# Feed-forward loop of a four-block model on one Trainium2 core: next batch's state turned first on TensorE, its statistics first on VectorE, its shift taken two batches ahead

## The chip, the cores and the metric

The kernel runs on one core of a Trainium2 chip. A core has five engines with a queue of instructions each: TensorE (PE: matrix products and transposes, with its weight loads, PEld, listed apart), VectorE (DVE), ScalarE (ACT), GpSimd (POOL) and SyncE (SP, which issues the transfers). The engines run side by side and wait for each other by semaphores; within one queue the instructions run in order. The metric is the time of one execution on the device in microseconds (us), the median of several runs.

## The reference, cut to what matters

Eight sequences of 512 tokens with 128 features go through a first pair of blocks (a state-space scan and a two-layer local-attention transformer) and a second pair (a gated product of multi-layer perceptrons, and attention with a mixture of experts). The change touches the second half of each of the transformer's two layers, the feed-forward part:

```python
def shift_token(t):                       # the second 64 features come from the token before
    t1, t2 = jnp.split(t, 2, axis=-1)
    t2 = jnp.pad(t2, ((0, 0), (1, 0), (0, 0)))[:, :-1]
    return jnp.concatenate([t1, t2], axis=-1)

x = x + o @ wo                            # the attention's result
h = shift_token(x)
mu = h.mean(-1, keepdims=True); var = h.var(-1, keepdims=True)
h = (h - mu) / jnp.sqrt(var + 1e-05) * lg + lb
h = h @ w1 + b1                           # 128 -> 2 x 341
a, g = jnp.split(h, 2, axis=-1)
x = x + (a * jax.nn.gelu(g, approximate=False)) @ w2 + b2     # 341 -> 128
```

## The kernel before

The state is held with the features in the 128 partitions and all 8 x 512 tokens along the free side (`state`). Each of the two layers has an attention stage, a meeting of all engines (`meet`), the feed-forward stage, and another meeting. The feed-forward stage is a loop over the `NB` = 8 batches of 512 tokens; the hidden width of 341 is cut into `FT` = 3 tiles. All engines but SyncE have a loop of their own over the same batches, written out by hand, and the order in each queue is the order of the code; nothing reorders it. Semaphores with a count per batch (`f_shifted_ready`, `f_h_turned`, `aggr_done`, ...) tie the loops together. The last batch is written out behind the loop on PE, DVE and ACT, since nothing comes after it.

For one batch the steps are:

- `shift_h` (DVE, L1474 and L1475): two copies write the shifted state to `f_h`, one for each half of the features. The first waits until PE has turned the previous `f_h`, as there is only one `f_h`.
- `turn_h` (PE, L2093): four transposes of `f_h` into bank 0, so that the tokens lie in the partitions. It waits until the normalisation before has read bank 0.
- `statistics` and `aggregate` (DVE, L1480 and L1486): mean and variance of each token, four instructions each.
- POOL (L796, L798): variance plus epsilon, and its power of -1/2 (the rstd).
- `normed` (DVE, L1494): four instructions read bank 0 and write the normalised `f_hn`.
- `turn_normed` (PE, L2100): four transposes of `f_hn` into bank 1, which ACT copies to `f_hnT` (L1104).
- For each of the three tiles PE makes two up products (L2107 for the linear half, L2108 for the gate), ACT takes Gelu of the gate (L1110), and DVE multiplies both (L1505). The banks of tile 0 are used again by tile 2, so the third pair of products waits for the first L1505.
- PE adds up three down products (L2117) in bank 6, and DVE adds them to the state (L1512, the residual).

The steps from the shift to the second transposes are done one batch ahead: while batch b goes through its products, batch b+1 is shifted, turned, normalised and turned back. In PE's queue the next batch's `turn_h` stands behind the first pair of up products, and `turn_normed` stands ahead of the third down product. In DVE's queue the next batch's shift and statistics come first, the aggregation behind the first L1505 and the normalisation behind the second.

Of the kernel before, what the change touches and what calls it, by code (L numbers as in the profile page):

```python
# [27 lines left out]
NB, SEQ = 8, 512  # L28
# [47 lines left out]
def build(nc, I, out):  # L76
    with ExitStack() as ctx:
# [1178 lines left out]
        def _(dve):  # L1256
# [131 lines left out]
            for l in range(LAYERS):  # L1388
# [82 lines left out]
                def shift_h(it, b, n):  # L1471

                    dve.wait_ge(f_h_turned.sem, f_h_turned.at(it, n))
                    dve.tensor_copy(f_h[0:HD], state[0:HD, bass.ds((b + n) * SEQ, SEQ)])  # L1474
                    dve.tensor_copy(f_h[HD:P, 1:SEQ], state[HD:P, bass.ds((b + n) * SEQ, SEQ - 1)]).then_inc(f_shifted_ready.sem, 1)  # L1475

                def statistics(it, n):
                    dve.wait_ge(f_h_turned.sem, f_h_turned.at(it, n + 1))
                    for m in range(MT):
                        ins = dve.bn_stats(f_stats[:, m], bank[0][:, m * P:(m + 1) * P])  # L1480
                    ins.then_inc(stats_done.sem, 1)

                def aggregate(it, n):
                    wait_alone(dve, stats_done.sem, stats_done.at(it, n + 1))
                    for m in range(MT):
                        ins = dve.bn_aggr(f_mv[:, m], f_stats[:, m])  # L1486
                    ins.then_inc(aggr_done.sem, 1)

                def normed(it, n):
                    dve.wait_ge(aggr_done.sem, aggr_done.at(it, n + 1))  # L1490
                    dve.wait_ge(rstd_done.sem, rstd_done.at(it, n + 1))
                    dve.wait_ge(norm_turned.sem, norm_turned.at(it, n))
                    for m in range(MT):
                        ins = dve.tensor_scalar(f_hn[:, m], bank[0][:, m * P:(m + 1) * P], f_mv[:, m, 0:1], f_rstd[:, m:m + 1], ALU.subtract, ALU.mult)  # L1494
                    ins.then_inc(f_normed.sem, 1)

                def ffn(b, it, nxt):
                    if nxt:
                        shift_h(it, b, 1)
                        statistics(it, 1)  # L1500
                    for j in range(FT):
                        dve.wait_ge(gelu_done.sem, gelu_done.at(it, j + 1))
                        if j == 0:
                            dve.wait_ge(f_down_filled.sem, f_down_filled.at(it, 0))
                        dve.scalar_tensor_tensor(out=f_act[:, j], in0=bank[2 + 2 * (j % 2)][:, :], scalar=b1s[:, j:j + 1], in1=f_gelu[:, j % 2],  # L1505
                                                 op0=ALU.add, op1=ALU.mult).then_inc(f_act_done.sem, 1)
                        if j == 0 and nxt:
                            aggregate(it, 1)
                        if j == 1 and nxt:
                            normed(it, 1)  # L1510
                    dve.wait_ge(f_down_filled.sem, f_down_filled.at(it, 1))
                    dve.scalar_tensor_tensor(out=batch(state, b), in0=bank[6][:, :], scalar=lcol[:, 2 * FT:2 * FT + 1], in1=batch(state, b),  # L1512
                                             op0=ALU.add, op1=ALU.add).then_inc(f_added.sem, 1)

                it_first = l * NB
                shift_h(it_first, 0, 0)
                statistics(it_first, 0)
                aggregate(it_first, 0)
                normed(it_first, 0)
                with dve.Fori(0, NB - 1) as b:  # L1520
                    ffn(b, dve.snap(l * NB + b), True)
                it_last = l * NB + NB - 1
                ffn(NB - 1, it_last, False)
                meet(dve, "dve", l * 3 + 2)

            dve.tensor_copy(n1b_wide, cols[:, R_N1B:R_N1B + 1].to_broadcast([P, P]))
# [330 lines left out]
        def _(pe):  # L1857
# [142 lines left out]
            for l in range(LAYERS):  # L2000
# [100 lines left out]
                    ins.then_inc(norm_turned.sem, 1)  # L2101

                def ffn(b, it, nxt):
                    pe.wait_ge(norm_turned_copied.sem, norm_turned_copied.at(it, 1))
                    for j in range(FT):
                        pe.wait_ge(f_act_done.sem, f_act_done.at(it, j - 1))
                        pe.matmul(bank[2 + 2 * (j % 2)][:, :], w1s[:, 0, j * P:(j + 1) * P], f_hnT, start=True, stop=True)  # L2107
                        pe.matmul(bank[3 + 2 * (j % 2)][:, :], w1s[:, 1, j * P:(j + 1) * P], f_hnT, start=True, stop=True).then_inc(up_filled.sem, 1)  # L2108
                        if j == 0 and nxt:
                            turn_h(it, 1)  # L2110
                    for j in range(FT):
                        pe.wait_ge(f_act_done.sem, f_act_done.at(it, j + 1))
                        if j == 0:
                            pe.wait_ge(f_added.sem, f_added.at(it, 0))
                        if j == FT - 1 and nxt:
                            turn_normed(it, 1)
                        ins = pe.matmul(bank[6][:, :], w2[:, j], f_act[:, j], start=(j == 0), stop=(j == FT - 1))  # L2117
                    ins.then_inc(f_down_filled.sem, 1)
# [244 lines left out]
```

## Time and profile before

| | us |
|---|---|
| median of three runs | 1579.92 (1578.38 to 1580.11) |
| profiled execution, its own time | 1582.34 |
| its span in the trace | 1580.6 |
| first feed-forward stage | 440.9 to 527.7 |
| second feed-forward stage | 931.9 to 1017.7 |

The profiled execution gives the duration of each instruction and what its engine waited for; its own time is a little over its span, as a launch has something around the first and last instruction. The stages' limits are the start of the first and the end of the last instruction of the feed-forward loop on DVE. Over the whole span PE is busy 92%, DVE 78%, ACT 56% and POOL 61%, but these are means over stages with different limits: in the feed-forward stages POOL does only the rstd, two small instructions per batch.

### The profile page before, as it was taken

The numbers are of one execution on the slowest core, as the hardware profiler recorded it, in microseconds if no ns is written. First come the engines' busy times: TensorE is split into PE (matmuls) and PEld (weight loads), VectorE is DVE, ScalarE is ACT, GpSimd is POOL, SyncE is SP. The second block draws the span as 40 slices with busy tenths as digits, with TensorE's granted clock in tenths as the row PEclk, the third lists the DMA queues.
The fourth block names the chain that finished last, engine by engine and source line by source line (L and its number), as shares of the span: only waits on it lengthen the run. The fifth ranks groups of instructions, "written<-read, shape, count | busy, mean of one in ns | idle before, by whom it ended". The sixth has DMA issues, their size and how long they took to land. (4 is left out here: it accounts for less than half of the span.)

```text
span 1580.6 us, 31856 instructions
## 1 busy us (share of the span) xinstructions
PE 1458.2 (92%) x10076; PEld 904.4 (57%) x10076; DVE 1236.5 (78%) x2719; ACT 887.1 (56%) x2111; POOL 966.6 (61%) x1021
## 2 busy tenths in 40 slices
PE   4799999999979699999999979899999998899995
PEld 2366666666634256666666644455556566676764
DVE  5699999999946389999999966556666778888864
ACT  3678777787722277877778742323333444344443
POOL 5699999999811379999999931124323454443510
PEclk9899999999979799999999989989999999999998
DMA  5011110110110010111111041000000000000001
GB/s 146 14 25 25 30 29 21 30 23 18 24 55 0 20 32 22 31 23 23 23 30 30 21 120 49 0 1 1 0 0 0 0 1 1 1 1 0 0 1 53
DMA packets 35676, 36.52 MB, mean 23 GB/s; under 512 B 6207, under 2 KB 25750, under 8 KB 35606
## 3 DMA queue, kind: packets, MB, share of 16 engines
q1 hardware_dynamic: 35524, 35.62, 8.9%
q8 instruction: 37, 0.61, 0.2%
q14 instruction: 33, 0.27, 0.1%
q10 hardware_dynamic: 82, 0.02, 0.0%
HBM read 14.66 MB, written 2.10 MB: 11 GB/s over the span
## 5 line engine op out<-in xcount | busy, mean ns | idle before, releaser
L1060 ACT ACTIVATE scratch<-bank,big,scratch 128x128 f32<-128x128 f32 x512 | 229.8, 462 | 35.7 <-DVE big L1409 35.7
L680 POOL TENSOR_TENSOR scratch<-scratch,pow_half 128x8 f32<-128x8 f32 x128 | 212.1, 1657 | 11.6 <-POOL scratch L676 2.0
L982 ACT ACTIVATE scratch<-bank 128x512 f32<-128x512 f32 x192 | 114.9, 599 | 123.3 <-PE bank L1898 103.8
L765 POOL TENSOR_TENSOR big<-big 128x512 f32 (+1 forms) x128 | 163.9, 1281 | 8.5 <-DVE big L1427 8.2
L1227 ACT ACTIVATE scratch<-bank,scratch 128x512 f32<-128x512 f32 x128 | 82.0, 685 | 136.9 <-PE bank L2299 115.4
L1420 DVE TENSOR_TENSOR_SCAN big<-big,bank 128x512 f32<-128x512 f32 x128 | 155.5, 1215 | 2.3
L1893 PE MATMUL bank<-scratch 128*128 128x512 f32 x256 | 141.1, 635 | 15.3 <-DMA scratch<-in_L_ffn_w 8.6
L2299 PEld LDWEIGHTS bank<-scratch 128*128 128x128 f32 x1024 | 124.1, 194 | 29.8 <-issue 23.4
L1956 PE MATMUL bank<-big,scratch 128*128 (+1 forms) x256 | 132.7, 601 | 0.0
L2044 PE MATMUL bank<-big,scratch 128*128 (+1 forms) x256 | 131.2, 595 | 0.0
L2299 PE MATMUL bank<-scratch 128*128 128x128 f32 x1024 | 125.4, 278 | 5.1 <-DVE rot_raw L1786 3.2
L2290 PE MATMUL bank<-scratch 128*128 128x512 f32 x256 | 121.4, 607 | 3.5 <-ACT scratch L1227 2.2
L1413 DVE SCALAR_TENSOR_TENSOR bank<-bank,scratch,big 128x512 f32<-128x512 f32 x128 | 96.5, 754 | 29.1 <-PE bank L1956 29.1
L1786 DVE SCALAR_TENSOR_TENSOR rot_raw<-bank,scratch,rot_raw 128x128 f32<-128x128 f32 x256 | 71.4, 342 | 46.8 <-PE bank L2299 45.4
L1060 ACT ACTIVATION_READ_ACCUMULATOR scratch<-bank,big,scratch 128x1 f32 x512 | 106.5, 208 | 0.0
L1907 PEld LDWEIGHTS bank<-ident,scratch 128*128 128x128 f32 x512 | 62.8, 143 | 75.2 <-issue 33.3
L1291 DVE TENSOR_REDUCE scratch<-scratch 128x8 f32<-128x512 f32 x128 | 87.0, 680 | 17.3 <-ACT scratch L971 16.0
L1427 DVE SCALAR_TENSOR_TENSOR big<-bank,scratch,big 128x512 f32<-128x512 f32 x128 | 96.1, 751 | 2.4
L1407 DVE TENSOR_REDUCE bank<-bank 128x4 f32<-128x512 f32 x128 | 88.7, 693 | 10.2 <-PE bank L2038 5.4
L805 POOL TENSOR_SCALAR scratch<-scratch 128x4 f32<-128x4 f32 x32 | 6.2, 193 | 139.0 <-DVE scratch L1559 138.4
L971 ACT ACTIVATE scratch<-bank 128x512 f32<-128x512 f32 x128 | 76.8, 601 | 25.3 <-PE bank L1893 25.3
L1143 ACT ACTIVATE scratch<-bank,scratch 128x512 f32<-128x512 f32 x92 | 63.2, 687 | 48.5 <-PE bank L2162 48.5
(252 smaller groups left out, 3447.2 us busy)
## 6 DMA issues: line engine op xcount, KB each, us to landing
scratch<-scratch SPq DMA_DIRECT2D x112, 128.0 KB, 2.3
big<-in_L_attn_x SPq DMA_DIRECT2D x16, 256.0 KB, 4.5
scratch<-in_L_attn_W SPq DMA_DIRECT2D x4, 512.0 KB
scratch<-big SPq DMA_DIRECT2D x16, 128.0 KB, 2.2
out<-scratch SPq DMA_DIRECT2D x4, 512.0 KB, 3.2
scratch<-big SPq DMA_DIRECT2D x16, 127.8 KB, 2.3
scratch<-in_L_ffn_wqkv SPq DMA_DIRECT2D x2, 768.0 KB
scratch<-in_L_attn_h_w SPq DMA_DIRECT2D x4, 256.0 KB
```

The source lines that it names most:

```text
L680: pool.tensor_tensor(rnorm[:, m % 2, h8], sumsq_c[:, h8], pow_half[:, 0:HEADS], ALU.pow).then_inc(rnorm_done.sem, 1)
L765: pool.tensor_tensor(batch(y_all, b), batch(y_all, b), ch[:, s % 2], ALU.add).then_inc(y_added.sem, 1)
L982: ins = act.activation(out_ap, in_ap, ACT.Copy)
L1060: ins = act.activation(probs[:, eo, r], bank[4 + eo][:, r * KEYS:(r + 1) * KEYS], ACT.Exp, scale=rnorm[:, m % 2, HEADS + h:HEADS + h + 1], ...
L1413: dve.scalar_tensor_tensor(out=bank[6][:, :], in0=bank[6][:, :], scalar=abc[:, 1, s:s + 1], in1=batch(u_all, b), op0=ALU.add, op1=ALU.mult ...
L1420: dve.tensor_tensor_scan(hs, abar[:, s % 2], bank[6][:, :], 0.0, ALU.mult, ALU.add).then_inc(scan_done.sem, 1)
L1427: dve.scalar_tensor_tensor(out=ch[:, s % 2], in0=bank[7][:, :], scalar=abc[:, 2, s:s + 1], in1=hs, op0=ALU.add, op1=ALU.mult).then_inc(sca ...
L1893: pe.matmul(bank[w][:, :], hpad[:, WIN + t * P:WIN + (t + 1) * P], wqkv[:, w], start=True, stop=True).then_inc(proj_filled.sem, 1)
L1956: pe.matmul(bank[6][:, :], wbc[:, 0, s % NSH], xt0[:, at], start=True, stop=True).then_inc(scan_b_filled.sem, 1)
L2044: pe.matmul(bank[7][:, :], wbc[:, 1, s], batch(xt0, b), start=True, stop=True).then_inc(scan_c_filled.sem, 1)
L2290: pe.matmul(bank[2 + n % 4][:, :], m_up[:, e, f * P:(f + 1) * P], e_zT[:, h], start=True, stop=True).then_inc(e_up_filled.sem, 1)
L2299: ins = pe.matmul(bank[6 + x % 2][:, i * P:(i + 1) * P], e_hid[:, x % 2, f, i * P:(i + 1) * P], m_dn[:, x, f], start=(f == 0), stop=(f == 1))
```

## The change

In PE's loop the four transposes of the next batch's shifted state move from behind the first pair of up products to the head of the turn, ahead of the wait for ACT's copy. In DVE's loop a turn now begins with the next batch's statistics and, right behind them, their aggregation; after these comes the shift, and it is the shift of the batch after the next. So `f_h` for the next batch is already there when a turn begins. The shift of the second batch moves ahead of the loop, between the first aggregation and the first normalisation. DVE's loop has one turn less, and two turns are written out behind it, the first of them without a shift. No instruction is added or dropped: each batch still has one shift, one pair of transposes, one of everything. ACT, POOL and SP are as before.

```diff
--- before.py
+++ after.py
@@ -1494,18 +1494,18 @@
                         ins = dve.tensor_scalar(f_hn[:, m], bank[0][:, m * P:(m + 1) * P], f_mv[:, m, 0:1], f_rstd[:, m:m + 1], ALU.subtract, ALU.mult)
                     ins.then_inc(f_normed.sem, 1)
 
-                def ffn(b, it, nxt):
+                def ffn(b, it, nxt, later):
                     if nxt:
-                        shift_h(it, b, 1)
                         statistics(it, 1)
+                        aggregate(it, 1)
+                    if later:
+                        shift_h(it, b, 2)
                     for j in range(FT):
                         dve.wait_ge(gelu_done.sem, gelu_done.at(it, j + 1))
                         if j == 0:
                             dve.wait_ge(f_down_filled.sem, f_down_filled.at(it, 0))
                         dve.scalar_tensor_tensor(out=f_act[:, j], in0=bank[2 + 2 * (j % 2)][:, :], scalar=b1s[:, j:j + 1], in1=f_gelu[:, j % 2],
                                                  op0=ALU.add, op1=ALU.mult).then_inc(f_act_done.sem, 1)
-                        if j == 0 and nxt:
-                            aggregate(it, 1)
                         if j == 1 and nxt:
                             normed(it, 1)
                     dve.wait_ge(f_down_filled.sem, f_down_filled.at(it, 1))
@@ -1516,11 +1516,13 @@
                 shift_h(it_first, 0, 0)
                 statistics(it_first, 0)
                 aggregate(it_first, 0)
+                shift_h(it_first, 0, 1)
                 normed(it_first, 0)
-                with dve.Fori(0, NB - 1) as b:
-                    ffn(b, dve.snap(l * NB + b), True)
+                with dve.Fori(0, NB - 2) as b:
+                    ffn(b, dve.snap(l * NB + b), True, True)
                 it_last = l * NB + NB - 1
-                ffn(NB - 1, it_last, False)
+                ffn(NB - 2, it_last - 1, True, False)
+                ffn(NB - 1, it_last, False, False)
                 meet(dve, "dve", l * 3 + 2)
 
             dve.tensor_copy(n1b_wide, cols[:, R_N1B:R_N1B + 1].to_broadcast([P, P]))
@@ -2101,13 +2103,13 @@
                     ins.then_inc(norm_turned.sem, 1)
 
                 def ffn(b, it, nxt):
+                    if nxt:
+                        turn_h(it, 1)
                     pe.wait_ge(norm_turned_copied.sem, norm_turned_copied.at(it, 1))
                     for j in range(FT):
                         pe.wait_ge(f_act_done.sem, f_act_done.at(it, j - 1))
                         pe.matmul(bank[2 + 2 * (j % 2)][:, :], w1s[:, 0, j * P:(j + 1) * P], f_hnT, start=True, stop=True)
                         pe.matmul(bank[3 + 2 * (j % 2)][:, :], w1s[:, 1, j * P:(j + 1) * P], f_hnT, start=True, stop=True).then_inc(up_filled.sem, 1)
-                        if j == 0 and nxt:
-                            turn_h(it, 1)
                     for j in range(FT):
                         pe.wait_ge(f_act_done.sem, f_act_done.at(it, j + 1))
                         if j == 0:
```

The line numbers behind the edited places move by two: L1505 before is L1507 after, L2093 is L2095, L2100 is L2102, L2107 and L2108 are L2111 and L2112, L2117 is L2119.

On DVE, the first part of the loop's body, before: the copies are the shift, `BN_STATS` the statistics, `BN_AGGR` the aggregation, L1505 the first product with Gelu, and ISA and REGISTER_ALU small instructions of the queue that work out addresses and counts.

```order
L1474 ISA
L1474 COPY scratch<-big 64x512
L1475 ISA
L1475 COPY scratch<-big 64x511
L1478 REGISTER_ALU
L1480 BN_STATS scratch<-bank 128x6 x4
L1502 ISA
L1505 SCALAR_TENSOR_TENSOR scratch<-bank,scratch 128x512
L1486 BN_AGGR scratch<-scratch 128x2 x4
```

Here the shift comes first, the statistics wait behind it for the transposes that it releases, and the aggregation stands behind the product. The same part of DVE's loop after the change, with the new line numbers:

```order
L1480 BN_STATS scratch<-bank 128x6 x4
L334 REGISTER_ALU
L1486 BN_AGGR scratch<-scratch 128x2 x4
L1474 ISA
L1474 COPY scratch<-big 64x512
L1475 ISA
L1475 COPY scratch<-big 64x511
L1504 ISA
L1507 SCALAR_TENSOR_TENSOR scratch<-bank,scratch 128x512
```

The aggregation now follows its statistics directly, and the two copies of the shift have moved from ahead of the statistics to between the aggregation and the first product with Gelu.

On PE, the head of the loop before: 128x512 is an up product, 128x128 x4 are the four transposes of `f_h`.

```order
L2106 ISA
L2107 MATMUL bank<-scratch 128x512
L2108 MATMUL bank<-scratch 128x512
L2090 REGISTER_ALU
L2093 MATMUL bank<-ident,scratch 128x128 x4
```

The transposes stand behind the first pair of up products. The same place in PE's loop after the change:

```order
L2093 REGISTER_ALU
L2095 MATMUL bank<-ident,scratch 128x128 x4
L2110 ISA
L2111 MATMUL bank<-scratch 128x512
L2112 MATMUL bank<-scratch 128x512
```

The four transposes have moved ahead of that pair, and ahead of the register work and the wait that belong to the first up product.

## Rows read from the trace of the kernel before

**Rows 1.** Busy us (instructions) by engine, steady stretch, then PEclk, DMA share, GB/s

```profile
470.00:518.00 48.00, 46.88 (x134) 19.61 (x133) 31.01 (x90) 13.29 (x20) 6.00 (x10) 1.00 0.00 0
```

**Rows 2.** Timeline, one turn: start, us, engine, line, what, out<-in, count [idle <-releaser]

```profile
507.81 0.66 PE L2100 MATMUL bank<-ident,scratch 128*128 128x128 f32 x4 [0.18 <-DVE scratch L1505]
...
508.30 1.02 PE L2117 MATMUL bank<-scratch 128*128 128x512 f32 x2
508.50 0.60 ACT L1104 ACTIVATE scratch<-bank 128x512 f32<-128x512 f32 x1 [1.79 <-PE bank L2100]
...
509.24 1.12 PE L2107 MATMUL bank<-scratch 128*128 128x512 f32 x2
...
510.15 0.41 DVE L1474 COPY scratch<-big 64x512 f32 x1
510.20 1.02 PE L2108 MATMUL bank<-scratch 128*128 128x512 f32 x2
...
511.06 0.66 PE L2093 MATMUL bank<-ident,scratch 128*128 128x128 f32 x4
511.35 0.69 ACT L1110 ACTIVATE scratch<-bank,scratch 128x512 f32<-128x512 f32 x1 [2.25 <-PE bank L2108]
...
511.55 1.02 PE L2107 MATMUL bank<-scratch 128*128 128x512 f32 x2
511.75 0.89 DVE L1480 BATCH_NORM_STATS2 scratch<-bank 128x6 f32<-128x128 f32 x4 [0.75 <-PE bank L2093]
...
512.68 0.75 DVE L1505 SCALAR_TENSOR_TENSOR scratch<-bank,scratch 128x512 f32<-128x512 f32 x1
513.34 0.37 DVE L1486 BATCH_NORM_AGGREGATE scratch<-scratch 128x2 f32<-128x6 f32 x4
...
513.48 1.13 PE L2107 MATMUL bank<-scratch 128*128 128x512 f32 x2
513.91 0.19 POOL L796 TENSOR_SCALAR scratch<-scratch 128x4 f32<-128x4 f32 x1 [8.27 <-DVE scratch L1486]
...
514.18 1.01 POOL L798 TENSOR_TENSOR scratch<-scratch,pow_half 128x4 f32<-128x4 f32 x1
514.19 0.75 DVE L1505 SCALAR_TENSOR_TENSOR scratch<-bank,scratch 128x512 f32<-128x512 f32 x1 [0.48 <-ACT scratch L1110]
...
515.28 1.36 DVE L1494 TENSOR_SCALAR scratch<-bank,scratch 128x128 f32<-128x128 f32 x4 [0.34 <-POOL scratch L798]
515.30 1.88 PE L2117 MATMUL bank<-scratch 128*128 128x512 f32 x4
...
515.58 0.69 ACT L1110 ACTIVATE scratch<-bank,scratch 128x512 f32<-128x512 f32 x1 [1.42 <-PE bank L2108]
...
516.57 0.74 DVE L1505 SCALAR_TENSOR_TENSOR scratch<-bank,scratch 128x512 f32<-128x512 f32 x1
...
517.36 0.66 PE L2100 MATMUL bank<-ident,scratch 128*128 128x128 f32 x4 [0.17 <-DVE scratch L1505]
```

**Rows 3.** Timeline, start of the first feed-forward stage

```profile
443.05 0.89 DVE L1480 BATCH_NORM_STATS2 scratch<-bank 128x6 f32<-128x128 f32 x4 [1.22 <-PE bank L2093]
...
444.08 0.38 DVE L1486 BATCH_NORM_AGGREGATE scratch<-scratch 128x2 f32<-128x6 f32 x4
...
446.05 1.36 DVE L1494 TENSOR_SCALAR scratch<-bank,scratch 128x128 f32<-128x128 f32 x4 [1.59 <-issue]
...
449.37 2.07 PE L2107 MATMUL bank<-scratch 128*128 128x512 f32 x2 [0.78 <-ACT scratch L1104]
```

**Rows 4.** Busy time by stretch, the first turn of each layer's loop

```profile
447.47:460.06 12.59, 11.75 (x24) 5.40 (x25) 5.31 (x17) 2.66 (x4) 1.20 (x2) 0.68 0.10 28
938.45:950.05 11.60, 10.60 (x25) 4.57 (x25) 5.39 (x17) 2.66 (x4) 1.20 (x2) 0.77 1.07 310
```

**Rows 5.** Timeline, POOL and DVE side by side in a later stage

```profile
1032.56 1.47 POOL L807 TENSOR_TENSOR scratch<-scratch,pow_half 128x4 f32<-128x4 f32 x1
...
1032.98 1.01 DVE L1536 TENSOR_SCALAR scratch<-scratch,cols 128x1536 f32<-128x1536 f32 x1
```

## The prediction

> **What bounds the kernel now.** I began with the busy time by stretch [rows 1]: in the steady part of the first feed-forward stage TensorE (PE) is busy 46.88 of 48.00 us at the full granted clock (1.00, the 2.4 GHz level), VectorE (DVE) 31.01, ScalarE 13.29. So PE sets the pace there, and what can be won is only its holes and bubbles. The stage runs twice, once per layer, between two meetings of all engines, so time saved inside it comes off the end of the program.
>
> Then I read one turn of the loop (one batch of 512 tokens) in the timeline [rows 2]. Call T the start of the four transposes of the normalised batch (507.81, L2100); the next turn's stand at 517.36, so a turn takes 9.55 us. The row of four weight passes (two matrix products) at T+7.49 lasts 1.88 us and the pairs last 1.02, so one pass takes (1.88-1.02)/2 = 0.43 us of PE's line. A turn has 18 passes, 7.74 us, and twice four transposes: from 507.81 to 508.30, 0.49 each time, 0.98 together. That makes 8.72; the other 0.83 us is waiting. The rows show three places. (a) The third up product (513.48) could start after four passes from 511.55 (the four transposes of L2093 at 511.06, plus 0.49), at 513.27, but it needs the first gated product of DVE (L1505, 512.68 to 513.43): 0.21, and 0.10 more because a pair that had to wait lasts 1.13 and not 1.02. (b) The transposes at 517.36 could start after four passes from 515.30, at 517.02: 0.34, since they wait for the third L1505 (516.57), which DVE does after the normalisation L1494; that one had itself waited 0.34 us for the rstd from GpSimd (POOL). (c) At the loop's head (509.24) 0.08, plus 0.10 of bubble. Together 0.83, so the turn is accounted for.
>
> **The change, part by part.** Nothing is added to the work: the same 8 transposes, 18 passes and 18 DVE instructions per batch. It moves three things.
>
> *Turning first on PE.* The four transposes of the next state move from behind the first up product to the loop's head, where PE waits for ScalarE's copy (508.50 to 509.10). What they wait for, the shifted state, is ready a turn earlier, so that wait is empty. Their 0.49 us stays on PE's line; they start at T+1.36 to T+1.43 (now the first up pass starts at T+1.43, 0.13 after the copy's end). I take T+1.43. The up passes run from T+1.92 without a bubble, the first product ends at T+3.64 and the second at T+5.36; before, the second ended at T+5.46.
>
> *Statistics first on DVE, the shift two batches ahead.* DVE finishes the residual at T+2.34 (the copy that follows it starts there now, 510.15). The transposes are done at T+1.43+0.66 = T+2.09, so the statistics no longer wait (0.75 us idle now) and run T+2.34 to T+3.23. The aggregation must then wait for its own statistics, as it does at the stage's start: 0.14 from 443.05+0.89 to 444.08 [rows 3]. It takes 0.37 (513.34) and ends at T+3.75. Of the two copies of the shift the first lasts 0.41 (510.15); the second starts at its end and releases PE's transposes at 511.06, so the pair takes 0.84 to 0.91. I take 0.84, T+3.68 to T+4.52, with a start 0.07 ahead of the end before it, as in the rows at 512.68 (0.75) and 513.34. Their register instructions stand behind the dispatched aggregation and are covered by its 0.37.
>
> *What follows.* Gelu 0 starts 0.72 after the start of the first product's last pass (511.35 against 510.63): T+3.93, and takes 0.69, so the first L1505 starts at T+4.65, bound by Gelu and not by DVE's queue, which is free at T+4.45. It ends at T+5.40; the third up product starts at T+5.44 (now T+5.67). The second L1505 now starts 1.35 after the start of its product's last pass (514.19 against 511.55+3×0.43 = 512.84); that pass starts at T+4.93, so it runs T+6.28 to T+7.03, and the normalisation starts at once, at T+6.95 (now T+7.47), because the rstd is asked for at T+3.75 and ready by about T+5.3, with 1.6 us to spare. The third L1505 follows 1.29 later as now (515.28 to 516.57), at T+8.25, where Gelu 2 ends too (515.58+0.69 is 2.79 after 513.48; T+5.44+2.79 = T+8.23). It ends at T+8.99 and the next turn begins at T+9.05, 0.79 after the third L1505's start, as now. PE's own line by then stands at T+8.98 (the third product from T+5.44 takes 1.82 with its bubble, the four down passes 1.72). So a turn shrinks from 9.55 to 9.05: **0.50 us**. If the transposes start at T+1.36 and their weights are loaded ahead, without the 0.06 of bubble, everything stands 0.13 earlier: 0.64. If the first L1505 gains nothing (still at T+4.87, so the third product at T+5.67), Gelu 2 ends at T+8.46, the third L1505 starts at T+8.48 and the turn is 9.28: 0.27. I take 0.50, since each row it rests on is a wait whose releaser I can date, and keep 0.27 to 0.64. There are six such turns per layer (from the second turn's transposes to the eighth's), 12 in all: 6.0 us, bounds 3.2 to 7.7. The last batch has nothing ahead of it on either side and keeps its time.
>
> *The first turn of each layer.* It lasts 12.59 and 11.60 us [rows 4] with a granted clock of 0.68 and 0.77, a mix of the 1.2 and 2.4 GHz levels: about 8.1 and 5.3 us at the lower one. Here the transposes move into PE's wait of 0.78 us ahead of the first up product (449.37, [rows 3]). They take twice 0.43 at the lower clock, but if the clock rises at the same moment, the slow microseconds saved are worth half: 0.43. The normalisation gains up to 0.3 as in the other turns. Against that, the new shift ahead of the first normalisation stands in DVE's idle 1.59 us [rows 3], where it runs beside POOL's rstd and may hold that up by 0 to 0.6; I take 0.2. Sum 0.55 per layer, bounds 0.2 to 1.0: 1.1 us.
>
> **Sum:** 6.0 + 1.1 = 7.1 us. From the profiled execution's own 1582.34 us that gives 1575.2; the median of the runs is 2.4 lower, 1579.92, so the forecast is **1572.8**. Bounds of the two sums: 3.6 to 9.7, or 1570.2 to 1576.3. The moment at which the clock rises is not in my hands: between the layers the time at the lower level differs by 2.8 us, worth half of that, 1.4, in either direction.
>
> **The port between DVE and POOL.** One row speaks against the change: POOL's power operation L807, the same shape as the rstd's, took 1.47 us at 1032.56 where the feed-forward's L798 takes 1.01, and DVE's 1536-wide operation on SBUF alone ran from 1032.98 to 1033.99, the power ending at 1034.03, just behind it [rows 5]. So a DVE instruction that reads and writes SBUF and a POOL instruction do get in each other's way, and the change puts the two copies exactly behind the aggregation that starts POOL's chain; before, no copy stood there. In that row it is POOL that ends late, and DVE, which started second, that does not wait out the power's 1.01 us. The Trainium skill, "SBUF — State Buffer", section "Who interferes with whom", says that a VectorE copy in its two-port mode and a GpSimd instruction exclude each other, that whichever issues first keeps the shared ports for its whole instruction and the other fully blocks. By that rule a copy behind a started power would wait about 1 us; the row above agrees that one of two ends late, but not that the power holds the ports throughout.
>
> **Rivals.** (1) *The copies are held by the power.* POOL's first small operation (0.20 after the aggregation) is blocked by the first copy, then both POOL operations get in front of the second copy, which waits until the aggregation's end plus 0.20+0.27+1.01 = T+5.23. Copies end at T+5.65, the first L1505 starts at T+5.60 instead of T+4.65, and the turn takes 9.05+0.95 = 10.00: 0.45 slower, 5.4 over 12 turns; less the first turns' 1.1 that is 1584.2, **slower**. It decides from 0.50 us of added wait per turn; from 0 to 0.20 the slack of DVE (T+4.45 against T+4.65) hides it. For it: the rule, and the position of the copies. Against: [rows 5], and that the second copy is queued right behind the first while the power comes 0.47 after the aggregation. Chance 0.06. (2) *The wait only changes its name:* statistics, aggregation and shift now all stand ahead of the first L1505, and with a few tenths of interference it comes as late as today. Then the turn is 9.28, 3.2 + 1.1: 1575.6, and with 0.3 more it is 9.55 and the time is within 0.2%, about 1579. Chance 0.26, of which 0.11 ends as faster. (3) *The clock rises later in the first turns, or nothing changes for a reason I don't see:* 1577 to 1580; chance 0.05. That the transposes aren't early is excluded: their input is written by T+4.52 of the turn before, over 6 us ahead.
>
> **How the numbers follow.** The forecast case (a turn of 8.9 to 9.2) has 0.63. Two tenths of a percent, 3.2 us, is about what a measurement of this kernel can tell from no change; faster means below 1576.8. Faster: 0.63 + 0.11 = 0.74; within: 0.15 + 0.05 = 0.20; slower 0.06. The range takes the sum's bounds, widened by about one microsecond for the clock's rise: 1569.5 to 1577.5, leaving out the nothing-gained end and the slower rival.
>
> **What would show it.** In the changed kernel's turn: transposes L2095 right behind the last down product, the first up product 0.49 later; statistics right behind the residual, without idle time; the first L1507 released by Gelu and not by DVE's queue; the normalisation without a wait for POOL; the turn 9.05. Rival 1 shows as copies of over 0.8 us, rival 2 as L1507 starting right at the second copy's end. The forecast is wrong if PE's head of the loop costs more than 0.1 of new bubble, or the first turns lose the lower-clock time I count as gained.

## The result and the profile after

| | before | changed |
|---|---|---|
| median, six runs each (us) | 1579.15 | 1571.30 |
| lowest to highest | 1577.04 to 1580.24 | 1569.26 to 1573.77 |
| profiled execution, own time | 1582.34 | 1571.17 |
| its span | 1580.6 | 1569.5 |
| first feed-forward stage | 86.75 | 81.52 |
| second feed-forward stage | 85.81 | 81.07 |

The ratio is 0.9951, with a 95% interval of 0.9941 to 0.9961: 6.2 to 9.3 us faster, 7.85 by the medians. In the profiled pair the two stages give 5.23 + 4.74 = 9.97 us. The pair's spans differ by 11.1, and 1.98 of that lies ahead of the first stage, in code that the change doesn't touch; so a single pair is no better than about 2 us as a measure of the whole, while the steady turns inside a stage agree within 0.02 us.

This is one steady turn of the changed kernel in the first layer, read from the timeline (start, us, engine, line, what, count, and in brackets the idle time ahead and its releaser); it answers to [rows 2], and T is 465.28.

```profile
465.28 0.66 PE L2102 MATMUL bank<-ident,scratch 128*128 128x128 f32 x4
...
465.77 1.02 PE L2119 MATMUL bank<-scratch 128*128 128x512 f32 x2
465.98 0.60 ACT L1104 ACTIVATE scratch<-bank 128x512 f32<-128x512 f32 x1 [1.53 <-PE bank L2102]
...
466.64 0.60 PE L2095 MATMUL bank<-ident,scratch 128*128 128x128 f32 x4
...
467.07 1.02 PE L2111 MATMUL bank<-scratch 128*128 128x512 f32 x2
...
467.63 0.88 DVE L1480 BATCH_NORM_STATS2 scratch<-bank 128x6 f32<-128x128 f32 x4
...
468.67 0.38 DVE L1486 BATCH_NORM_AGGREGATE scratch<-scratch 128x2 f32<-128x6 f32 x4 [0.16 <-DVE scratch L1480]
...
468.97 0.39 DVE L1474 COPY scratch<-big 64x512 f32 x1
469.08 0.69 ACT L1110 ACTIVATE scratch<-bank,scratch 128x512 f32<-128x512 f32 x1 [2.51 <-PE bank L2112]
...
469.25 0.19 POOL L796 TENSOR_SCALAR scratch<-scratch 128x4 f32<-128x4 f32 x1 [7.57 <-DVE scratch L1486]
469.37 0.42 DVE L1475 COPY scratch<-big 64x511 f32 x1
469.52 1.13 POOL L798 TENSOR_TENSOR scratch<-scratch,pow_half 128x4 f32<-128x4 f32 x1
...
469.83 0.75 DVE L1507 SCALAR_TENSOR_TENSOR scratch<-bank,scratch 128x512 f32<-128x512 f32 x1
...
470.63 1.13 PE L2111 MATMUL bank<-scratch 128*128 128x512 f32 x2
...
471.43 0.75 DVE L1507 SCALAR_TENSOR_TENSOR scratch<-bank,scratch 128x512 f32<-128x512 f32 x1 [0.86 <-ACT scratch L1110]
...
472.10 1.36 DVE L1494 TENSOR_SCALAR scratch<-bank,scratch 128x128 f32<-128x128 f32 x4
472.45 1.88 PE L2119 MATMUL bank<-scratch 128*128 128x512 f32 x4
...
472.73 0.69 ACT L1110 ACTIVATE scratch<-bank,scratch 128x512 f32<-128x512 f32 x1 [1.33 <-PE bank L2112]
...
473.45 0.75 DVE L1507 SCALAR_TENSOR_TENSOR scratch<-bank,scratch 128x512 f32<-128x512 f32 x1
...
474.26 0.66 PE L2102 MATMUL bank<-ident,scratch 128*128 128x128 f32 x4
```

The turn takes 8.98 us where it took 9.55. The transposes of the next state (L2095) stand right behind the last down product at T+1.36 and the first up product follows them 0.43 later, at T+1.79. On DVE the statistics start at T+2.35 with no idle time ahead, the aggregation at T+3.39, the copies at T+3.69 and T+4.09, and the first product with Gelu (L1507) at T+4.55, 0.06 after its Gelu's end (469.08+0.69) and 0.04 after the second copy's (469.37+0.42). The normalisation (472.10) has no wait for POOL any more. Two small holes are left on PE: the third up product (470.63) still waits for the first L1507, and the transposes at 474.26 for the third one.

In the seventh turn no shift is left to do, so the same code runs without the copies. The timeline of the changed kernel there:

```profile
505.44 1.01 POOL L798 TENSOR_TENSOR scratch<-scratch,pow_half 128x4 f32<-128x4 f32 x1
...
505.71 0.75 DVE L1507 SCALAR_TENSOR_TENSOR scratch<-bank,scratch 128x512 f32<-128x512 f32 x1 [0.76 <-ACT scratch L1110]
```

The first L1507 now waits for its Gelu (0.76 us idle ahead of it) and starts at T+4.52 (T = 501.19), 0.03 earlier than with the copies. That turn lasts 8.96. The power (L798) takes 1.01 here and 1.13 with the copies beside it.

The first turns of the two layers, by stretch (us, then busy us of PE, PEld, DVE, ACT and POOL, granted clock, DMA share, GB/s), answer to [rows 4]:

```profile
445.17:456.31 11.14, 11.08 (x25) 5.28 (x25) 5.43 (x17) 2.66 (x4) 1.33 (x2) 0.73 0.15 46
931.84:942.07 10.23, 10.23 (x24) 4.93 (x25) 5.51 (x17) 2.66 (x4) 1.33 (x2) 0.80 1.14 326
```

They last 11.14 and 10.23 us, against 12.59 and 11.60, at a granted clock of 0.73 and 0.80 against 0.68 and 0.77. PE has 0.06 us of idle time in the first and none in the second; before it had 0.84 and 1.00 (12.59-11.75, 11.60-10.60).

At the start of the first stage (timeline, answers to [rows 3]) the power beside the new copies takes 1.14, and DVE's idle time ahead of the first normalisation is 0.98 instead of 1.59:

```profile
442.50 1.14 POOL L798 TENSOR_TENSOR scratch<-scratch,pow_half 128x4 f32<-128x4 f32 x1
443.74 1.37 DVE L1494 TENSOR_SCALAR scratch<-bank,scratch 128x128 f32<-128x128 f32 x4 [0.98 <-issue]
```

### The profile page after: what moved, and what is told of

Its sections match the earlier page's. It is cut to its first block and busy times, and to the rows that moved or that the text cites. A ratio compares the mean times of both kernels' runs of the same rounds, so it can differ in the third digit from the quotient of the medians.

```text
span 1569.5 us, 31822 instructions
## 1 busy us (share of the span) xinstructions
PE 1452.3 (93%) x10076; PEld 904.3 (58%) x10076; DVE 1236.7 (79%) x2719; ACT 887.9 (57%) x2111; POOL 969.6 (62%) x1021
```

## The experiments

All numbers of steady turns come from the profile of each run; the eight batches of a layer give six steady turns and they agree within 0.02 us, but for the last one where no shift is left to do (8.96 in the changed kernel and in *copies under the power*, 9.63 in DVE's part alone).

| run | steady turn | first turns | time |
|---|---|---|---|
| before | 9.55 | 12.59, 11.60 | 1579.15 |
| before again | 9.55 | 11.62, 11.49 | 1577.91 (one run) |
| changed | 8.98 | 11.14, 10.23 | 1571.30 |
| changed again | 8.98 | 9.81, 10.35 | 1569.87, ratio 0.9947 (0.9929 to 0.9964) |
| PE's part alone | 11.25 | 11.24, 10.78 | 1597.57, ratio 1.0107 (1.0086 to 1.0128) |
| DVE's part alone | 10.53 | 13.10, 13.19 | 1590.70, ratio 1.0069 (1.0051 to 1.0087) |
| aggregation late | 9.22 | 10.75, 10.82 | 1575.31, ratio 0.9977 (0.9964 to 0.9990) |
| transposes behind the copy | 9.17 | 11.69, 12.28 | 1572.75, ratio 0.9959 (0.9944 to 0.9974) |
| before, PE's wait filled | 9.55 | 10.68, 10.53 | 1579.16, ratio 1.0004 (0.9994 to 1.0013) |
| copies under the power | 9.57 | 9.70, 10.55 | 1573.37 (one run) |
| transposes early | 8.83 | 9.61, 10.64 | 1566.35, ratio 0.9922 (0.9904 to 0.9940) |
| gate first | 8.89 | 11.20, 11.15 | 1570.40, ratio 0.9948 (0.9930 to 0.9966) |
| gate first and transposes early | 8.61 | 11.04, 10.41 | 1563.54, ratio 0.9900 (0.9882 to 0.9917) |

Each ratio is against the kernel before on the same chip.

**PE's part alone.** The edit is the diff's last hunk on the kernel before; DVE keeps its order.

```diff
                 def ffn(b, it, nxt):
+                    if nxt:
+                        turn_h(it, 1)
                     pe.wait_ge(norm_turned_copied.sem, ...)
...
-                        if j == 0 and nxt:
-                            turn_h(it, 1)
```

> PE's part alone: the four transposes of the next state at the head of PE's turn, DVE in the order of before (shift of the next batch at the turn's start, after the residual). My theory: the transposes are worth nothing there without a shift made a turn earlier. The shift is ready only at T+3.18 (T is the start of the turn's transposes of the normalised batch), so PE stands still from about T+1.4 to T+3.25, the first Gelu ends at T+6.4, and a turn takes about 11.1 us where it took 9.55: 12 turns, +18 us against before, about 1597. The rival, that the gain came from filling PE's wait for the copy and that the order on DVE matters little: a turn of 9.1 to 9.6, time 1571 to 1580.

A turn took 11.25 us and the program 1597.57. The timeline of one turn shows PE standing at the loop's head until the second copy of the shift. The first Gelu starts at T+5.82 (T = 479.26), where it started at T+3.54 before:

```profile
482.58 0.65 PE L2093 MATMUL bank<-ident,scratch 128*128 128x128 f32 x4 [1.81 <-DVE scratch L1475]
...
485.08 0.69 ACT L1110 ACTIVATE scratch<-bank,scratch 128x512 f32<-128x512 f32 x1 [4.54 <-PE bank L2110]
```

The forecast 11.1 and 1597 held; the rival fell. Turning first is a loss of 1.7 us a turn unless the shift is made a turn earlier.

**DVE's part alone.** The changed kernel with PE's transposes back behind the first pair of up products.

```diff
                 def ffn(b, it, nxt):
-                    if nxt:
-                        turn_h(it, 1)
                     pe.wait_ge(norm_turned_copied.sem, ...)
...
+                        if j == 0 and nxt:
+                            turn_h(it, 1)
```

> DVE's part alone: statistics and aggregation first and the shift two batches ahead, PE in the order of before (the four transposes behind the first pair of up products). My theory: the statistics now wait until T+3.9 for the transposes, aggregation and shift follow, the first product with Gelu starts at T+6.05 where it was at T+4.87, and the third up product waits for it: a turn of about 10.4 us, 12 x 0.9 = +11 us against before, about 1590. The rival, that the early shift alone gives the gain because it leaves the path between residual and transposes: a turn of 9.0 to 9.4, time 1572 to 1577.

10.53 a turn and 1590.70. The statistics wait 1.45 us for the transposes, and the third up product 1.32 us for the first product with Gelu, which stands behind statistics, aggregation and shift:

```profile
483.95 0.89 DVE L1480 BATCH_NORM_STATS2 scratch<-bank 128x6 f32<-128x128 f32 x4 [1.45 <-PE bank L2095]
...
486.96 1.13 PE L2109 MATMUL bank<-scratch 128*128 128x512 f32 x2 [1.32 <-DVE scratch L1507]
```

So neither part is worth anything alone: they cost 1.7 and 1.0 us a turn, and together they save 0.57.

**Aggregation late.** The changed kernel, with the aggregation behind the first product with Gelu again.

```diff
                         statistics(it, 1)
-                        aggregate(it, 1)
...
+                        if j == 0 and nxt:
+                            aggregate(it, 1)
                         if j == 1 and nxt:
                             normed(it, 1)
```

> The changed kernel with the aggregation back in its old place, behind the first product with Gelu. My theory: the normalisation then waits for POOL again (rstd ready at about T+7.1 where DVE is free at T+6.8), the third product with Gelu comes 0.3 later and the turn is 9.3 us where the changed kernel has 8.98: 12 x 0.33 = 4 us above the changed kernel, about 1575. The rival, that PE's own line sets the turn and DVE has slack: 8.98, 1571.

9.22 a turn, 0.25 above the changed kernel (0.33 was expected), and 1575.31. The normalisation waits for POOL again, and the third product with Gelu follows it:

```profile
472.80 1.37 DVE L1494 TENSOR_SCALAR scratch<-bank,scratch 128x128 f32<-128x128 f32 x4 [0.24 <-POOL scratch L798]
...
474.09 0.74 DVE L1506 SCALAR_TENSOR_TENSOR scratch<-bank,scratch 128x512 f32<-128x512 f32 x1
```

The early aggregation is therefore worth 0.25 of the 0.57. The other 0.32, by difference, is what the transposes at the loop's head and the shift made ahead save together; no run divides it further, as each of the two alone costs time.

**Transposes behind the copy.** The changed kernel; the wait for ScalarE's copy stands ahead of the transposes.

```diff
                 def ffn(b, it, nxt):
+                    pe.wait_ge(norm_turned_copied.sem, ...)
                     if nxt:
                         turn_h(it, 1)
-                    pe.wait_ge(norm_turned_copied.sem, ...)
```

> The changed kernel with the four transposes of the next state behind the wait for ScalarE's copy instead of ahead of it, all else as changed. In the steady turns the copy ends at about T+1.30, just where PE's line is free, so only the loading of the weights ahead is lost: 9.05 to 9.10 us a turn where the changed kernel has 8.98, about 1.2 us in all. In the first turn of each layer PE's hole of about 0.8 us in front of the copy comes back. Two theories of the first turns' gain of 1.4 us (forecast 0.55): (A) the granted clock rises earlier because PE has no hole there; then with the hole the rise comes 1 to 2 us later counted from the first transposes of the normalised batch, and the first turns are 1.3 to 2 us longer than with the change (12.5 and 11.5 us). (B) the clock rises at a moment of its own; then the first turns are 0.4 to 0.9 us longer and the rise does not move with the hole.

The steady turn is 9.17, 0.19 above the changed kernel and more than the 0.07 to 0.12 expected: the copy ends at T+1.29 (476.34+0.60), but the transposes start only at T+1.53, 0.24 later, and 0.17 later than in the changed kernel:

```profile
475.65 0.66 PE L2102 MATMUL bank<-ident,scratch 128*128 128x128 f32 x4
...
476.34 0.60 ACT L1104 ACTIVATE scratch<-bank 128x512 f32<-128x512 f32 x1 [1.53 <-PE bank L2102]
...
477.18 0.63 PE L2095 MATMUL bank<-ident,scratch 128*128 128x128 f32 x4
```

The first turns grew to 11.69 and 12.28, 0.5 to 2.1 longer than in the changed kernel's profile. That spread is as wide as the difference between theories A and B, so this run decides nothing between them.

**Before again, and before with PE's wait filled.** The first is the kernel before, unchanged; the second adds to it, in each layer, four transposes ahead of the loop, into a bank of its own, that nothing reads.

```diff
                 turn_normed(it_first, 0)
+                for m in range(MT):
+                    pe.transpose(bank[7][:, m * P:(m + 1) * P], f_hn[:, m], ident[:])
```

> The kernel before once more, unchanged, for its first turns alone: counted from the first transposes of the normalised batch, TensorE stays at the lower clock level for 8.1 and 5.2 us in the kernel before (12.59 and 11.60 us a first turn), 6.2 and 7.7 in DVE's part alone, 6.2 and 7.5 with the transposes behind the copy, all with PE's hole ahead of the first up product: mean 6.8. Without the hole (changed kernel 6.1 and 4.1, PE's part alone 6.3 and 4.7, aggregation late 4.6 and 4.7) the mean is 5.1. If the hole decides, this run lies near 6.8 in the mean of its two layers; if not, anywhere between 4 and 8. Its steady turns are 9.55.

> The kernel before with four more transposes ahead of each layer's loop on PE: the normalised batch is turned a second time, into a bank that this stage does not use, in PE's wait for ScalarE's copy; nothing reads it. Steady turns 9.55 as before. If filling PE's hole makes the clock rise earlier: 4 to 6 us at the lower level counted from the first transposes, first turns of about 11.2 us, and about 1.5 us less in all than before, 1577.5. If the clock rises regardless: 5 to 8 us, first turns as before or 0.1 to 0.2 longer, 1579 to 1579.5.

The first turns by stretch, before again:

```profile
445.76:457.38 11.62, 10.62 (x24) 4.54 (x24) 5.40 (x17) 2.66 (x4) 1.20 (x2) 0.77 0.13 39
934.13:945.62 11.49, 10.49 (x24) 4.56 (x24) 5.40 (x17) 2.66 (x4) 1.20 (x2) 0.78 1.12 325
```

and with the wait filled:

```profile
447.61:458.29 10.68, 10.46 (x28) 5.17 (x28) 5.40 (x17) 2.66 (x4) 1.20 (x2) 0.84 0.15 46
936.04:946.57 10.53, 10.30 (x29) 5.11 (x29) 5.41 (x17) 2.66 (x4) 1.20 (x2) 0.85 1.15 324
```

Both kernels have the same steady turns. The first turns are 0.94 and 0.96 us shorter with the wait filled, at a granted clock of 0.84 and 0.85 against 0.77 and 0.78. By the granted clock, the time at the lower level after the first transposes was 5.3 and 5.0 us in the kernel before again, not the 6.8 expected of the hole, and 3.4 and 3.1 with the hole filled. Yet the time of the whole program did not fall: 1579.16, ratio 1.0004 with an interval of 0.9994 to 1.0013, where about 1.5 us less was expected. That profiled execution itself took 1580.43 though its stages were 84.44 and 84.29, shorter than before; what it lost lies outside them, in unchanged code.

**Changed again.** The changed kernel once more, unchanged.

> The changed kernel once more, unchanged, beside the two runs of this call: 1571 to 1572, steady turns 8.98. Its first turns: without PE's hole the time at the lower clock level so far was 3.0 to 6.3 us, mean 4.4, with the hole 5.0 to 8.1, mean 6.4; this run lies below 6.3 in both layers, its first turns between 9.6 and 11.2 us.

Its first turns by stretch:

```profile
446.31:456.12 9.81, 9.81 (x25) 4.79 (x25) 5.51 (x17) 2.66 (x4) 1.33 (x2) 0.84 0.16 50
929.91:940.26 10.35, 10.35 (x25) 4.93 (x25) 5.50 (x17) 2.66 (x4) 1.33 (x2) 0.79 1.14 327
```

At 9.81 and 10.35 us they lie inside the expected 9.6 to 11.2, and 9.81 against 11.14 shows how much a first turn of the same code varies.

**Copies under the power.** The changed kernel with three small instructions between aggregation and shift, so that the copies begin when POOL's power has just begun. They write a tile that nothing reads.

```diff
                     if later:
+                        for m in range(3):
+                            dve.bn_stats(prod_low[:, m * 8:m * 8 + 6], bank[0][:, m * P:(m + 1) * P])
                         shift_h(it, b, 2)
```

> The changed kernel with three more statistics instructions (0.22 us each, of the same bank, into a tile that nothing reads) between aggregation and shift, so that the two copies begin at about T+4.36, some 0.1 us after POOL's power has begun (T+4.24 to T+5.25). If a started POOL instruction keeps the ports for its whole time, the first copy waits for the power's end: it lasts about 1.2 us, the first product with Gelu starts near T+6.0 and the turn is about 10.4. If it keeps them only while it reads or writes its few elements: copies of 0.4 us, the power longer (1.1 to 1.5), the first product with Gelu at T+5.15, a turn of 9.5 to 9.6.

```profile
479.39 1.29 POOL L798 TENSOR_TENSOR scratch<-scratch,pow_half 128x4 f32<-128x4 f32 x1
479.41 0.40 DVE L1474 COPY scratch<-big 64x512 f32 x1
...
479.83 0.42 DVE L1475 COPY scratch<-big 64x511 f32 x1
480.28 0.75 DVE L1509 SCALAR_TENSOR_TENSOR scratch<-bank,scratch 128x512 f32<-128x512 f32 x1
```

The first copy starts 0.02 us after the power and takes 0.40, the second 0.42, as ever; the power takes 1.29 instead of 1.01. The first product with Gelu starts at T+5.13 (T = 475.15) and the turn is 9.57: the second reading, by its numbers. The copies were not held.

**Two ways on, and both together.** The changed kernel leaves two holes on PE. *Transposes early* puts the transposes of the normalised batch ahead of the wait for the third product with Gelu; *gate first* makes the third tile's gate product first, into bank 7, so that only the linear half waits for the first product with Gelu; ScalarE's Gelu of that tile then reads bank 7.

```diff
+                        if j == FT - 1 and nxt:
+                            turn_normed(it, 1)
                         pe.wait_ge(f_act_done.sem, f_act_done.at(it, j + 1))
...
-                        if j == FT - 1 and nxt:
-                            turn_normed(it, 1)
```

```diff
                     for j in range(FT):
+                        if j == 2:
+                            pe.matmul(bank[7][:, :], w1s[:, 1, j * P:(j + 1) * P], f_hnT, ...)
                         pe.wait_ge(f_act_done.sem, f_act_done.at(it, j - 1))
...
```

> The changed kernel with the transposes of the normalised batch ahead of the wait for the third product with Gelu instead of behind it. PE's line reaches that place at T+8.89, the normalisation ends at T+8.2, the third product with Gelu at T+8.95: the transposes start 0.09 earlier and the third down product, 0.49 behind them, no longer waits. A turn of 8.89 where it is 8.98: 12 x 0.09 = 1.1 us, about 1570.2. If DVE still sets the turn, 8.98.

8.83 a turn, better than the 8.89 expected: the transposes start 0.03 before the product ends that they used to wait for, and their weights are loaded ahead. The time, 1566.35, is 3.9 below the expected 1570.2, more than the turns account for (12 × 0.15 = 1.8 against the changed kernel); the rest is not explained.

```profile
481.54 0.75 DVE L1507 SCALAR_TENSOR_TENSOR scratch<-bank,scratch 128x512 f32<-128x512 f32 x1
...
482.26 0.60 PE L2102 MATMUL bank<-ident,scratch 128*128 128x128 f32 x4
```

> The changed kernel with the gate of the third tile first, into a bank of its own, and the transposes of the normalised batch where the change left them, behind the wait for the third product with Gelu. PE no longer waits 0.2 us for the first product with Gelu. My theory: the turn stays at 8.96 to 8.98, since the third product with Gelu stands behind the normalisation on DVE (from T+6.83 on) and the transposes wait for it at T+8.95 whatever PE has done before; about 1571. The rival, that a hole closed on PE comes off the turn: 8.76, 1568.5.

8.89, between the theory's 8.98 and the rival's 8.76. The third product with Gelu does stand behind the normalisation, but in the changed kernel it waited 0.07 longer than that, for its own Gelu (472.73+0.69 = 473.42); with the gate first it starts 1.28 after the normalisation and not 1.35:

```profile
482.10 1.36 DVE L1494 TENSOR_SCALAR scratch<-bank,scratch 128x128 f32<-128x128 f32 x4
...
483.38 0.74 DVE L1507 SCALAR_TENSOR_TENSOR scratch<-bank,scratch 128x512 f32<-128x512 f32 x1
...
484.17 0.66 PE L2102 MATMUL bank<-ident,scratch 128*128 128x128 f32 x4
```

> The changed kernel with both of its remaining holes on PE closed: the transposes of the normalised batch stand ahead of the wait for the third product with Gelu (as in the run before, turn 8.83), and the third tile's gate product is made first, into a bank of its own that this stage did not use, so that PE has 0.86 us of work while the first product with Gelu frees the bank of the other half. Then nothing but PE's line is left: 18 passes of 0.43 are 7.74, twice four transposes about 0.43 each 0.86: 8.60 to 8.65 a turn, 12 x 0.2 = 2.3 us less than with the transposes early alone, about 1564. If DVE's chain of normalisation and products sets the turn, 8.83 stays.

8.61 a turn, as PE's own line gives it, and 1563.54, 1.0% below the kernel before (ratio 0.9900, 0.9882 to 0.9917). The changed kernel run beside it took 1569.87. The difference is 6.3, of which the turns give 12 × 0.37 = 4.4 us; the rest is not explained. The timeline:

```profile
479.37 1.02 PE L2111 MATMUL bank<-scratch 128*128 128x512 f32 x2
...
480.24 1.02 PE L2113 MATMUL bank<-scratch 128*128 128x512 f32 x2
...
482.24 0.74 DVE L1507 SCALAR_TENSOR_TENSOR scratch<-bank,scratch 128x512 f32<-128x512 f32 x1
...
482.81 0.60 PE L2102 MATMUL bank<-ident,scratch 128*128 128x128 f32 x4
...
483.25 1.02 PE L2123 MATMUL bank<-scratch 128*128 128x512 f32 x2
```

The passes of the third tile follow at 0.43 from each other (479.37, 480.24) and the transposes at 482.81 no longer wait for the L1507 that ends at 482.98.

## Why the prediction was right, and where it was not

**The time.** Forecast 1572.8, measured 1571.3, inside the range; the gain was 7.85 where 7.1 was forecast. The sum's two terms were not equally good.

**The steady turns** (forecast 0.50 each, 12 of them, 6.0) gave 0.575: 57.30 became 53.84 us for the six turns of the first layer and 57.33 became 53.84 in the second, 6.95 together. The chain was the one forecast, step for step, up to a tenth: statistics T+2.35 (2.34), aggregation T+3.39 (3.37), copies done T+4.51 (4.52), first product with Gelu T+4.55 (4.65), third up product T+5.35 (5.44), normalisation T+6.82 (6.95), third product with Gelu T+8.17 (8.25), next turn T+8.98 (9.05). The tenth is the choice at the loop's head: I took T+1.43 with a bubble, and the run shows the other case that I had priced, T+1.36 with weights loaded ahead. Its full 0.64 did not come: it needs the third product with Gelu at T+8.12, but its Gelu ended at T+8.14 (473.42) and it started at T+8.17. PE's part alone and DVE's part alone show that the early transposes and the early shift need each other, and the late aggregation that 0.25 of the turn hangs on POOL's rstd.

**The first turns** were mis-sized. Forecast 0.55 per layer with an upper bound of 1.0 (the terms 0.43 + 0.3 - 0.2 add up to 0.53); the profiled pair shows 1.45 and 1.37, and the mean of four first turns of the kernel before (11.83) against four of the changed one (10.38) 1.44. The 0.2 of the copies falls ahead of the turn, so 0.73 of the forecast stands against that 1.44. The step that failed in these profiles is the assumption that "the clock rises at the same moment", which put an earlier rise at nothing: at the lower level PE spent 8.1, 5.2, 5.3 and 5.0 us after the first transposes before, and 6.1, 4.1, 3.2 and 4.3 after. Take half of this time off each turn, as the prediction priced it, and 8.5, 9.0, 9.0 and 9.0 us are left before and 8.1, 8.2, 8.2 and 8.2 after. By this estimate about 0.7 of the 1.44 is the gain that was forecast, and the other 0.7 is the earlier rise. The kernel before with the wait filled leaves 9.0 and 9.0 as well, so its shorter first turns are the rise alone.

Whether the change itself brings the rise forward is a question of its own. Over all runs the mean time at the lower level was 6.4 with the hole ahead of the first up product (8 first turns, 5.0 to 8.1) and 4.6 without it (18 first turns, 3.0 to 6.3). The two ranges overlap, and filling the hole in the kernel before shortened the first turns of its profile without making the program faster. So that the change brings the rise forward is likely from the profiles and not settled, and whether that is worth anything in the whole time is open.

**The copies ahead of the first normalisation** were taken at 0.2 us. The stage's lead to the first transposes of the normalised batch was 6.64 us against 6.52 in the second layer, 0.12 longer; in the first it was 0.32 shorter (6.18 against 6.50), where the very first transposes ran at a higher granted clock (0.63 us against 1.08).

**Rival 1, the copies held by the power:** refuted. POOL's first small instruction ran under the first copy in its usual 0.19 us (469.25). The power stretched to 1.13 in the changed kernel and to 1.29 where copies and power were made to start together; the copies took 0.38 to 0.42 in both. The Trainium skill ("SBUF — State Buffer", "Who interferes with whom") states that whichever issues first keeps the shared ports for its whole instruction. In this order and for so small a POOL instruction, that is not what the runs show: by the profile, whose POOL spans are rough, the power had started 0.02 us before the copy, and it was the power that ended late. A lead of 0.02 us is too small to be sure of the order; in [rows 5] the power led by 0.42, and there too it was the power that took longer.

**Rival 2, the wait changes its name:** in the steady turns the first product does wait for DVE's queue and no longer for Gelu, but this costs only 0.03 us. The copies end at T+4.51 and the first Gelu at T+4.49; without copies, in the seventh turn, the product starts 0.03 earlier. So one step of the forecast failed: the first product was to be bound by Gelu, with DVE's queue free 0.20 us before it (T+4.45 against T+4.65). The Gelu ended 0.13 earlier than forecast, and the product started 0.04 after the second copy's end where an overlap of 0.07 was assumed.

**The total's scatter.** The steady turns' 6.95 is most of the 7.85. With the first turns' 2.8 as the profiles show them it would be 9.8, just above the interval of the first comparison (6.2 to 9.3) and inside that of the second (0.9929 to 0.9964, 5.7 to 11.2). In seven comparisons of kernels with the early transposes (the changed one twice, PE's part alone, aggregation late, transposes early, gate first, and both together) the time is below what the twelve steady turns alone give by -0.2 to 4.0 us, about 1.7 in the mean; this fits the 1.1 that was forecast as well as the 2.8 of the profiles. The kernel before with PE's wait filled, which by its profile gains only the earlier rise, is 0.9 us above the kernel before by the medians. So the runs bear out the steady turns, and leave open how much of the first turns' gain is kept.

## What to carry to other kernels

When a loop works one step ahead on several engines, price the move on the whole ring of engines: here PE's early transposes lost 1.7 us a turn alone, DVE's new order lost 1.0, and together they saved 0.57. The turns of this case were forecast to about 0.15 us from the row-to-row lags of one turn of a profile taken earlier, with every wait replaced by the latest of its releasers. Once a hole is closed, look for the next wait that was tied to it by the order of the code only: the transposes waited for a product that they don't read, and the gate for a bank that it need not use; freeing both gave another 4.4 us by the turns.

## What was not expected of the hardware

POOL's power of 128 x 4 elements lasts 1.01 us without a copy beside it, 1.13 when a VectorE copy on SBUF ends under it, and 1.29 when two copies start with it, while the copies keep their 0.4 us. Putting a wait ahead of four transposes that was fulfilled just before they were due (T+1.29 against T+1.36) started them 0.17 us later and cost 0.19 a turn: they began 0.24 after the copy they waited for had ended, where the changed kernel starts them without a gap. The first turn of a stage that begins at the lower clock level varied between 9.81 and 11.14 us in the same code, far more than the steady turns' 0.02.
